# A decoder layer with a mixture of experts: the instruction order of all five engines laid out anew

### What does this kernel compute?

```python
x = layernorm(x + attn(x))            # one head: softmax(q k^T) v / sqrt(128)
x = layernorm(x + xattn(x, c, c))     # 8 heads of 16, gated linear attention (mLSTM)
x = layernorm(x + ffn(x))             # 8 experts, 2 chosen per row

# xattn: ig, fg gates from [x, c, c]; cs = cumsum(log_sigmoid(fg))
log_D = tril(cs[:, None] - cs[None, :]) + ig;  D = exp(log_D - max(log_D))
C = (qh @ kh.T / 4) * D;  h = C / (max(|sum(C)|, exp(-max)) + eps) @ vh
# then h is normalised by head and scaled by out_w
# ffn: scores by expert = |x W_A|, the best 2 are weighed by softmax,
y[e] = (silu(x W_A[e] W_B[e]) * (x W_up[e])) @ W_down[e];  out = sum(w[e] * y[e])
```

### What was edited?

The five strings of ORDER are replaced by five others. Each has the same letters in the same numbers as before: no step, buffer, semaphore, wait or count differs, and only the order of an engine's steps is another. The new order was laid out by a model in which VectorE and GpSimd can't use the SBUF ports that they share at the same time. The strings of ScalarE and SyncE are cut here.

```diff
@@ -29,25 +29,25 @@
 UNITS = (2, 3, 2, 1)
 LANES = "pilcajvkmqunhrwbsxgdyfeo"
 ORDER = {
-    "T": "apaaaapppppapappjpppppppppajqajmaaamamujaumqamumumqumauajqaauauaqqmjmamjmuahumqhumuhaqmjhuamuaahuaum"
-         "ajqmqamjumuauqhumqhmahjumuahmqajahuauaqjrmmmmuahuamuqhumqhmuhaamjhaauuaauqjmamamuxmugqjghmauhujmqdhg"
-         "umuadghqxmjhuamuamqdmamuguadqguahudmqghamdghxjmdghdgmauhdgdgxujqrdgdgdgdguaxujqdmgmdgmdamgdagaaxuhgd"
-         "guadmqdaghdumudhqjmuhaumxqjgguhdgjuqdgxmdgdgdmgmdgxumdgudhqgmduhgdmguhqxmdggdhdgmdghxudgdgurdgdgxqdg"
-         "dgduudgxgddggdgdgxdhdgegdgdedexhggedgdgxedgdhdgehdggxedgdedghedgxgedodggedgdgxededgegdgodgxedgdgdedg"
-         "eedoeeeoeeeoeeeoeeeeeoo",
...
-    "V": "pvappppaiaiavjjjqaqvaqqanqqanjqqjnavqnqajnqaqqaqhnhjqjqnhanhqvaqnjqqnanqahqnjhqjhjqhrnrqnaqvnqaqwahn"
-         "qqhaqwhnjqhjanvjaqqnanqaqgghjnqqjnqhhqgghjvnqqanqqnggaqnghaqhganhgghrggrggjqqwjgngjqgqwgngngaaggqqag"
-         "hnqqahnhqqjfgjggnhgfqfgngqnggffgqqgffffhgfqgqhjngghgnghrggrggqqgwgwngggnggnggeggeehggggefghfgefhggff"
-         "gefffghrggeffefggeffgfgfwewgoggoegegggeoeeeoefefofeefefoeefeffoffof",
-    "G": "vcccavkkkjkankkvjknknaknkjvnkknankkkjvwnksnssssanskksvsjknnkaknjkvnknknakwkssssjsnsnsksssksvsanfkkff"
-         "fjknfnffffkfnwsssssnssnsefffffffffffffewfefefefffefffefefff",
...
+    "T": "apaaaappppaajapjqppppapjppaaamapmppamuaumqmppumuaqmjjaumuaqaauauqqjjmmmaumauuqhumqhmahjuaumahqamaajh"
+         "umujqamamumuquauhqmjhamahuamuaahqjmjhuauaqrmmmmuauhjmquhamuaahqumuahqamjhuaumammumujquuhqmahjmhuxumq"
+         "ghgmajhumugmqgmudmudaqaaauxuhqgmghdamdahgmghdumduhxqaggdjdjrggddxdgdugaujaggdadaaxmqdmgdgdgduaguamxq"
+         "mggdhduduadgjmdhjmqhmuhujmqhuxuggmdgdgmqxmdgdgdmudguxqgdhgdmgduhdgmuxghdqdgmghdgdmghxudgdguqrdgdgxdg"
+         "dgududgxgddggddggxddggdgddxhggedgdgxedgdedgehdgxgdedghgededgxgdhdegegdhdgxegodgdgedgdegxedggdedgdede"
+         "eoeeeoeeoeeeeeoeeeoeeoo",
...
+    "V": "vpaiaiapppvapjjjaqaqvaqqanqqjnqqjnaqqnqaqjnanqahvqnjqhjqahhjavnqqaqnqannqjqhnhjqahjqahrnarnqqanqqvjw"
+         "qjhqwnhqahqnhjnqaqanqqvnanqhjqnjqhhqgghjvnqqgnqqgnanaqhgnqghahggahqrggrggqjwjggnjwggaqngaqgnggaqqgag"
+         "nghjnqqjhhjqqfhfngggfgnqqgfgfnfgqqgfggfhfgfgnqqhggnghghrggrggqqwgwgngggggggnggnggeggegfegfhggffefgfg"
+         "fehggffhggfffgfgfefghegrggweeggwogeeeoefeofefeeoeffefoeeefoefeoffof",
+    "G": "vcccavkkkjkaknkvjkknnankkkjvknankknjkvwknasnssksjsnkksnvsnaksnkkjvnkknnakkwssssjsnsnssksakssnskvffjf"
+         "nffnkffkffkfnwssssssssnnfffffffffffffefefwefffefefeffeffeff",
...
 }
```

More of the change, by code:

```diff
@@ L38 @@
[L38 to L42, removed]
@@ L49 @@
-    "S": "lcllllbbbblxxxlbbxbbybbxbbybbxbbybbbbybbbbybbbyxxxbbxbbybbxbbybfbxbfbybbxbbybbxbbybbbbybbbbyxxbbbyxb"
-         "bxbbybbxbbybbxbbfybfbbbyfbbbyyfff",
+    "T": "apaaaappppaajapjqppppapjppaaamapmppamuaumqmppumuaqmjjaumuaqaauauqqjjmmmaumauuqhumqhmahjuaumahqamaajh"
[4 more added lines that the diff above has]
+         "eoeeeoeeoeeeeeoeeeoeeoo",
@@ new lines @@
+    "A": "aaaaaaapjpppapjppapamaampapmupummpupmunamaumujaauaunjmmamaumuuhunmhmahuaumjhaamajhuaumnammumuuauhnmh"
+         "amjhuaamuahjmahuaunmmmmuauhmjhuawmuanahumuhamajhuaunmmmumuuunhmahmjuhxumghgmajhumungmgmudmudaaauxunh"
+         "agmghdamdhgmghdumduhxaggddggddxdjgduwgaujnaggdadaxmdamgdgdgduagumxmggdhdudunadgmdhmjhmuhujmhuxunggmd"
+         "gdgmxdgmdgdmudguxgdhgdmgduhdgfmugxnhdfdgmghdgdmghxudgdgudgdgxdgdwgudundgxgddggddggxddggdgddxhggedgdg"
+         "xdgdedgehdgxgdedghgdedgxgdhdggdhdgfxegefdgdgedfdgegxedgwgddgdedeeeeeeeeeeeeefff",
@@ L51 @@
+    "S": "lclllllbbbblxxxbbxbbybbxbbybbxbbybbbbybbbbybbbyxxxbbxbbybbxbbybbxfbbyfbbxbbybbxbbybbbbybbbbyxxbbbyxb"
+         "bxbbybbxbbybbxbbybbfbfbybbfbyyfff",
 }
```

### Where does the old version spend its time?

The page is one execution under the profiler, slowest core; times in us unless marked ns, Lnnn a source line. Parts: engine busy times, 40 slices in busy tenths (PEclk is TensorE's granted clock), DMA queues, the critical chain, the costliest instruction groups (busy, mean ns, idle before and its releaser), DMA issues. The chain is left out here.

```text
span 493.8 us, 9063 instructions
## 1 busy us (share of the span) xinstructions
PE 400.6 (81%) x2682; PEld 281.7 (57%) x2706; DVE 357.4 (72%) x1076; ACT 244.1 (49%) x600; POOL 292.0 (59%) x319
## 2 busy tenths in 40 slices
PE   6858869887868879999869987998969889799840
PEld 4735435453434545567748655867857667586530
DVE  1744797798787887988897769988844478875860
ACT  2565464754644655665455635665523533653222
POOL 7241554566398863553588897744582477515771
PEclk9997997999878979999999997999987989899985
DMA  8980101001033012223544542756856757461111
GB/s 196 293 247 1 44 0 44 2 1 44 1 118 106 29 55 65 82 80 124 196 162 145 207 126 96 236 188 228 293 182 228 230 173 261 164 215 33 49 42 43
DMA packets 61361, 62.10 MB, mean 126 GB/s; under 512 B 6640, under 2 KB 49152, under 8 KB 61312
## 3 DMA queue, kind: packets, MB, share of 16 engines
q1 hardware_dynamic: 57728, 54.17, 33.0%
q0 software_dynamic: 3584, 7.35, 5.1%
HBM read 16.34 MB, written 14.88 MB: 63 GB/s over the span
## 5 line engine op out<-in xcount | busy, mean ns | idle before, releaser
L1021 PE MATMUL psG<-xsT,expert_w 128*128 128x128 f32 x616 | 85.9, 287 | 1.0 <-DMA expert_w<-wts 1.0
L1021 PEld LDWEIGHTS psG<-xsT,expert_w 128*128 128x128 f32 x616 | 79.7, 202 | 7.1 <-issue 4.0
L1036 PE MATMUL psT<-expert_w,hidden_rows 128*128 128x128 f32 x308 | 52.8, 296 | 16.4 <-DVE hidden_rows L1618 14.6
L1036 PEld LDWEIGHTS psT<-expert_w,hidden_rows 128*128 128x128 f32 x308 | 43.7, 200 | 38.5 <-DVE hidden_rows L1618 27.6
L709 POOL TENSOR_TENSOR qmask<-x1T,headmask 128x512 f32<-128x512 f32 x32 | 33.7, 1061 | 41.7 <-PE psB L942 29.4
L1145 ACT ACTIVATE decay<-psM 128x512 f32<-128x512 f32 x64 | 38.4, 600 | 36.0 <-PE psM L924 31.8
L718 POOL TENSOR_TENSOR hrstd<-hvar,minushalf 128x16 f32<-128x16 f32 x16 | 46.5, 2907 | 14.8 <-DVE hvar L1381 14.8
L924 PE MATMUL psM<-decay_x,decay_w 128*128 128x512 f32 x64 | 40.8, 638 | 15.0 <-issue 5.8
L1203 ACT ACTIVATE hidden_rows<-psG 128x256 f32<-128x256 f32 x77 | 29.5, 384 | 43.8 <-PE psG L1021 43.2
L1613 DVE SCALAR_TENSOR_TENSOR hidden_rows<-hidden_rows,psG 128x256 f32<-128x256 f32 x77 | 31.9, 414 | 17.6 <-ACT hidden_rows L1203 16.9
L1361 DVE SCALAR_TENSOR_TENSOR cmat<-psB,decay 128x512 f32<-128x512 f32 x52 | 34.5, 685 | 13.5 <-PE psB L942 7.4
(11 more groups left out here) (272 smaller groups left out, 931.2 us busy)
## 6 DMA issues: line engine op xcount, KB each, us to landing
expert_w<-wts SPq DMA_DIRECT2D x77, 384.0 KB, 2.7
chunk_rows<-xs_d SPq DMA_DIRECT2D x17, 256.0 KB
ys_d<-chunk_rows SPq DMA_DIRECT2D x17, 256.0 KB
xs_d<-zeros SPq DMA_DIRECT2D x14, 256.0 KB, 3.9
xin<-in_x SPq DMA_DIRECT2D x8, 256.0 KB, 3.2
cin<-in_ctx SPq DMA_DIRECT2D x8, 256.0 KB, 3.5
out<-y_out SPq DMA_DIRECT2D x8, 256.0 KB, 2.5
chunk_rows<-in_L_ffn_W_down SPq DMA_DIRECT2D x1, 1024.0 KB, 6.9
```

What stands on the lines that cost most here:

```text
L1021: ins = pe.matmul(psG[n % 2][:, c0:c0 + S], expert_w[n % AHEAD][:, s * F + f * 128:s * F + (f + 1) * 128], xsT[j % 2][:, i, :], start=True ...
L1036: ins = pe.matmul(psT[:, 0:128], hid[n % 2][:, f * S:(f + 1) * S], expert_w[n % AHEAD][:, 2 * F + f * D:2 * F + (f + 1) * D], start=(f == ...
```

### How fast was the old version?

| | before |
|---|---|
| median of 3 runs | 496.95 us |
| profiled execution, its own time | 495.58 us |
| its span | 493.8 us |
| PE busy | 400.6 us (81%), 2682 matmuls |
| DVE busy | 357.4 us (72%), 1076 instructions |
| POOL busy | 292.0 us (59%), 319 instructions |
| ACT busy | 244.1 us (49%), 600 instructions |
| PE idle before the down matmuls L1036, by VectorE's product L1618 | 14.6 us |
| mean granted TensorE clock | 0.926 |

### What was expected?

No engine bounds the kernel alone; the order sets the time, within 93 us of idle TensorE. Half of 10 us of stretching on the path avoided, fit and ends counted as about nothing: 497 - 5 = 492 us, range 481 to 504.

### Did it help?

The kernel now needs 3.4% less time.

The changed kernel takes 478.64 us (median of 3 runs, 478.49 to 479.11), the kernel before 496.95. The ratio is 0.966 with a 95% interval of 0.959 to 0.974. Timed again in more runs beside the kernel before it took 477.08 us against 498.29, a ratio of 0.960 (0.954 to 0.966). It is faster by 3.4 to 4%, outside the range of the prediction (481 to 504 us). Executions more than 1.5% longer than the fastest of the same kernel are in the medians but not in the ratios, so where the two differ the ratio counts.

The account below looks back on a forecast made before the run.

Parts of the forecast that it names:

- the stretching of VectorE: VectorE operations slowed beside GpSimd tensor operations: some 30 us of VectorE's 357, a third of it, 10 us, on the path.
- avoids perhaps half of that: GpSimd's steps stay tied to the same phase of each group, so a new order saves only 5 us of stretching.
- fit waits better or worse: Waits between engines: planned durations nearer the real ones help, a port model locking out too much hurts; nothing on balance.
- this margin: Whole kernel: the order sets the time within the 93 us in which TensorE is idle.
- the dense tail keeps its form: Kernel's end: dense tail unchanged in form, so neither start nor end should move by more than some us.
- The strongest way to the other side: Model serialises too much, transposes, decay and expert steps come late: some 2 us in each of 8 groups, 513 us; slower by over 2%: 0.16.
- the middle of the run: Stretch where TensorE and VectorE each work some 39 of 50 us, taken to show that neither bounds alone.
- operations with two SBUF inputs only: Claim that stretching hits only VectorE operations with two SBUF inputs beside a GpSimd tensor operation; no separate size.

Follow-up runs that it names:

- the old order with powers: Kernel before, its order kept; GpSimd's tensor operations from the third group on, and its dense-part products, replaced by powers of like length: 487.26 us, ratio 0.987.

### Why was the prediction wrong?

The main cause of the measured 18 us (3.4 to 4%) is a better fit of the handovers behind the last x2T (the transposition of the last group's rows), where expert blocks, combine steps and the dense experts of the last unit share the engines, on top of less stretching of VectorE by GpSimd ahead of it. The full gain needs both: the new order up to the last x2T alone gave 0.4%, and behind it alone 1.0%. Stretching is that an operation of VectorE takes longer when it meets certain operations of GpSimd: an addition took 1.15 us beside a multiplication of GpSimd and 0.42 us without. In the traces the two parts are about equal: TensorE is idle for 57.7 us instead of 65.6 up to its last x2T, and for 19.3 us instead of 27.7 behind it.

That the fit counts by itself is shown by taking most of the stretching out of both kernels, with GpSimd's operations replaced by others of about the same length that don't stretch VectorE: the old order took 487.3 us and the new one 474.9, a gap of 12.4 us. With the same replacement, the old order up to the last x2T and the new one behind it took 477.3 us, so nearly all of this gap lies behind the last x2T. That the stretching counts too is shown with the new order only behind the last x2T: this took 489.9 us (1.0% faster than the kernel before) with the stretching and 477.3 us (4.0% faster) without it. With the replacement it no longer matters much which order stands ahead of the last x2T (0.960 and 0.961 of the time before), so what the new order gives there is less stretching and little else.

Point by point:

- The prediction put the stretching of VectorE at some 30 us, and a third of it, 10 us, on the path. The 30 us was about right: with GpSimd's operations replaced from the third group on, VectorE was busy for 327.9 us instead of 357.4. The share on the path has no one value. It was 1.3%, 6 to 7 us, with the old order behind the last x2T, and 3.0%, some 15 us, with the new one there.
- It said that a new order avoids perhaps half of that, 5 us. The mechanism held: VectorE's busy time fell by 12.1 us, and idle TensorE up to the fourth x2T fell from 43.1 to 35.7 us, where taking the stretching out of the old order brought it to 36.4 us.
- It said that the new order can fit waits better or worse, and counted this as nothing on balance. This is the step that failed. The fit was worth the 12.4 us that remain between the two orders without the stretching. TensorE was idle for 93 us in the kernel before, and the prediction named this margin and then gave none of it to a change that consists of nothing but order.
- It said that the dense tail keeps its form, so that neither end moves by more than some us. This failed too, and for the same reason. The last expert block came from 448.5 to 430.1 us. The letters at the very end look alike; those between the last x2T and the last down don't.
- The strongest way to the other side, engines that wait for each other because the model locks out too much (513 us), didn't happen. The new order still lets VectorE and GpSimd meet (an addition beside a multiplication of GpSimd takes 1.15 us in its trace too), and the busy times of TensorE, ScalarE and GpSimd are those of before to within 0.7 us.
- Two readings were off, without harm to the sum. The stretch in which TensorE and VectorE both work some 39 of 50 us, which it called the middle of the run, is 50 to 100 us of 494; from 200 to 250 us TensorE is busy for 46.6 us. And the stretching doesn't hit operations with two SBUF inputs only, as the last section shows.

The clock is a part of all this. In the trace of before TensorE was idle for 3.19 us at 393.7 us; its clock was at 2.4 GHz up to 397 us (granted 1.00), from 397 to 401 us the mean grant was 0.57, 1.2 GHz for most of that time, and from 401 to 405 us it was 1.00 again. The Trainium skill (TensorE: Matmul & The Clock Gate, Part 1: The HAM clock gate) says that an idle array falls to 1.2 GHz and comes back after sustained work, and these rows agree. With this stall and one like it taken out by three small moves in the old order, both falls were gone. The changed kernel's mean grant is 0.942 against 0.926. Over 37 runs of the kernel before, 0.01 more of mean grant went with 2.4 us less, so by my estimate this difference is some 4 us of the gain. That it follows from fewer stalls, and isn't a cause beside them, is argued from these two places.

Two things stay open. The new order up to the last x2T alone gave 0.4% and behind it alone 1.0%, in sum less than the 3.4 to 4% of the whole. In the three traces the parts do add up (the spans are 6.4, 9.7 and 16.9 us shorter than before), but the traces of the two halves are of runs 4 us faster than their medians. Brought to one clock by the 2.4 us above, which is an estimate, the halves give 4.5 and 5.6 us and the whole some 15.5. So the clock of single runs is a part of the shortfall, and no run shows the rest; that the part behind, laid out for one arrival pattern, loses when the part ahead delivers another is a guess. And no single wait carries the gain behind the last x2T: with two stalls of over 3 us there, the 3.19 us above and one of 3.31 us, taken out of the old order by three small moves the time fell by 0.5% only (494.3 us beside 498.5), and the next combine that waited for its rows stopped TensorE for 2.05 us from 406.2 us on.

### What carries over to other kernels?

With in-order engines, idle time of the leading engine is what a new order can win: look at it by stage, and give a change of order a share of it rather than nothing. Test a contention theory by putting work of the same length in place of what contends, under both orders; less busy time on a helper (12 us here) isn't its price on the path. Test the two causes together as well as one by one: here the stretching was worth 1.3% with the old order behind the last x2T and 3.0% with the new one. Don't expect a half of a good order, joined to a half of another, to bring half the gain, or one mended stall to bring its own length: here they gave 0.4%, 1.0% and 0.5%.

### What did the runs show of the hardware?

Only some GpSimd operations stretch VectorE. Of VectorE's operations with two SBUF inputs, 16 started during a qmask (a multiplication of 128x512 on GpSimd) in the trace of before, with 858 ns of it left on average, and took 718 ns longer than undisturbed. 18 started during a power of 2.9 us (`hrstd`), with 1087 ns left on average, and took at most 1 ns longer on average; both engines read two SBUF operands there. The timeline of the old order with powers shows the scaling that took 1.25 us beside a qmask at 0.43 us beside two powers:

```profile
106.38 1.99 POOL L681 TENSOR_TENSOR spare<-ones,minushalf 128x4 f32<-128x4 f32 x2
106.45 0.43 DVE L1403 TENSOR_TENSOR hn<-u_sb,hscale 128x256 f32<-128x256 f32 x1 [0.81 <-POOL hscale L738]
106.92 0.43 DVE L1407 TENSOR_TENSOR res<-hn,x 128x256 f32<-128x256 f32 x1
```

```profile
271.09 1.05 POOL L709 TENSOR_TENSOR qmask<-x1T,headmask 128x512 f32<-128x512 f32 x1
271.10 1.09 DVE L1271 TENSOR_SCALAR negmax<-rowmax 128x4 f32<-128x4 f32 x1
```
